# SyncE's order: reading the first sequence's stacks ahead of writing the second sequence's low parts

**Profile.** One profiled execution on the slowest core, in us unless ns is written; L12 is line 12 of the kernel. 1 busy time (PEld: TensorE's weight loads), 2 busy tenths in 40 slices (PEclk: granted clock), 3 DMA queues, 4 the chain that ended last, 5 costly groups with the idle time before them and its releaser, 6 DMA issues.

```text
span 86.2 us, 1979 instructions; the slowest of 8 cores (83.0 to 86.2 us)
## 1 busy us (share of the span) xinstructions
PE 73.5 (85%) x521; PEld 47.7 (55%) x521; DVE 58.6 (68%) x181; ACT 43.4 (50%) x96; POOL 31.1 (36%) x54
## 2 busy tenths in 40 slices
PE   2997489899987979999966599999999699696970
PEld 1335188577745736445522384543878387494860
DVE  3354689976638999978779417426745998986770
ACT  0601178973104988797785465694334345502510
POOL 5430699891000004999999000360000342000000
PEclk9999999999999999999999965999999999999999
DMA  0989959957992000000000000000000000001001
GB/s 3 167 261 282 320 172 242 259 139 145 289 257 65 0 0 0 11 0 0 0 0 0 0 8 0 4 0 0 0 8 0 0 0 0 4 4 61 8 0 61
DMA packets 5099, 5.96 MB, mean 69 GB/s; under 512 B 456, under 2 KB 4168, under 8 KB 5080
## 3 DMA queue, kind: packets, MB, share of 16 engines
q1 hardware_dynamic: 4800, 5.49, 24.2%
q10 hardware_dynamic: 288, 0.34, 1.8%
HBM read 3.99 MB, written 1.84 MB: 68 GB/s over the span
## 4 chain that ended last, share of the span: by engine, by line
PE 52%; DMA 13%; DVE 11%; issue 10%; SPq 7%; ACT 3%; POOL 1%; DVEq 1%; ACTq 0%; POOLq 0%
PE pv_bank L964 10%; PE score_bank L923 9%; DMA x_sb<-x 7%; PE max_bank L909 6%; DMA k_stack<-qk_parts 6%; SPq L348 4%; PE max_bank L826 3%; PE turn_max_bank L949 3%; PE max_bank L1080 2%; PE max_bank L1025 2%; PE max_bank L1009 1%; PE score_bank L1072 1%; PE score_bank L1080 1%; DVE k_masked L648 1%; PE max_bank L1010 1%
## 5 line engine op out<-in xcount | busy, mean ns | idle before, releaser
L686 DVE TENSOR_REDUCE neg_max<-max_bank 128x2 f32<-128x512 f32 x32 | 21.4, 689 | 5.6 <-PE max_bank L909 3.3
L569 ACT ACTIVATE probs<-score_bank 128x512 f32<-128x512 f32 x32 | 18.0, 597 | 7.1 <-PE score_bank L923 6.5
L923 PE MATMUL score_bank<-q_stack,k_stack 128*128 128x256 bf16 x64 | 13.9, 282 | 0.5 <-ACT fbv L542 0.5
L964 PE MATMUL pv_bank<-probs,v_hat 128*32 128x256 f32 x128 | 10.2, 397 | 0.4 <-ACT probs L569 0.4
L909 PE MATMUL max_bank<-k_stack,q_stack 128*128 128x256 bf16 x44 | 10.1, 275 | 0.4 <-DMA k_stack<-qk_parts 0.4
L908 PE MATMUL max_bank<-k_masked,q_direct 128*128 128x256 f32 x40 | 9.5, 384 | 0.4 <-DVE neg_max L686 0.4
L908 PEld LDWEIGHTS max_bank<-k_masked,q_direct 128*128 128x128 f32 x40 | 7.4, 190 | 1.8 <-issue 0.8
L923 PEld LDWEIGHTS score_bank<-q_stack,k_stack 128*128 128x128 bf16 x64 | 5.9, 101 | 3.1 <-issue 2.2
L972 PE MATMUL max_bank<-blank 128*128 128x512 bf16 x15 | 5.5, 537 | 2.2 <-DVE blank L608 1.6
L410 POOL TENSOR_TENSOR rstd_f<-var_eps_f,half_pow 128x2 f32<-128x2 f32 x2 | 1.4, 708 | 15.6 <-DVE var_eps_f L626 15.6
L909 PEld LDWEIGHTS max_bank<-k_stack,q_stack 128*128 128x128 bf16 x44 | 4.1, 97 | 4.7 <-issue 3.9
(11 more groups left out here) (228 smaller groups left out, 150.6 us busy)
## 6 DMA issues: line engine op xcount, KB each, us to landing
w_sb<-w SPq DMA_DIRECT2D x1, 904.0 KB, 9.0
qk_parts<-parts SPq DMA_DIRECT2D x4, 192.0 KB, 2.7
q_stack<-qk_parts SPq DMA_DIRECT2D x2, 384.0 KB
k_stack<-qk_parts SPq DMA_DIRECT2D x4, 192.0 KB
w_sb<-w SPq DMA_DIRECT2D x1, 512.0 KB, 6.8
qk_parts<-parts SPq DMA_DIRECT2D x4, 128.0 KB, 2.7
w_sb<-w ACTq DMA_DIRECT2D x1, 266.0 KB, 6.0
x_sb<-x SPq DMA_DIRECT2D x2, 128.0 KB, 4.3
```

Source lines behind the costliest of these rows:

```text
L569: nc.scalar.activation(probs[:, e % PROBS_RING, :], score_bank[e % RING][:, :], ACT.Exp, scale=SCALE).then_inc(exp_done, 1)
L686: nc.vector.tensor_reduce(neg_max[:, m // GROUP, :, m % GROUP], max_bank[m % RING][:, :].rearrange("p (t s) -> p t s", t=TT), AX.X, ALU.ma ...
L923: return nc.tensor.matmul(score_bank[e % RING][:, tile_of(t, S)], k_stack[n][:, half, j, tile_of(t)], q_stack[n][:, j, :], start=True, sto ...
L964: ins = nc.tensor.matmul(pv_bank[32 * c:32 * c + 32, b * S:(b + 1) * S], v_hat[n][:, t, a, 4 * b + c, :], probs[:, (g * GROUP + c) % PROBS ...
```

**Timings so far.**

| | before |
|---|---|
| time, median of 3 runs | 87.83 us (87.68 to 88.08) |
| time of the profiled execution | 87.78 us |
| its span, slowest core (core 7) | 86.2 us |
| spans of the eight cores | 83.0 to 86.2 us |
| PE, DVE, ACT busy, share of the span | 85%, 68%, 50% |
| chain that ended last: PE, DMA, SPq | 52%, 13%, 7% |
| DMA k_stack<-qk_parts, share of that chain | 6% |
| one read of q_stack, one read of k_stack | 384 KB, 192 KB |

**Task.**

```python
def _L0_attn_ref(x, Wq, bq, Wk, bk, Wv, bv, Wp, bp):      # x is already normalised
    q = heads(Wq, bq); k = heads(Wk, bk); v = heads(Wv, bv)
    att = softmax(einsum('nhsd,nhtd->nhst', q, k) * SCALE)
    y = einsum('nhst,nhtd->nhsd', att, v)
    return einsum('nsd,ed->nse', y, Wp) + bp

x = x + _L0_attn_ref(_layernorm(x), ...)
x = x + _L0_ffn_ref(_layernorm(x), ...)
x = x + _L1_attn_ref(_layernorm(x), ...)                  # linear attention
x = x + _L1_ffn_ref(_layernorm(x), ...)
```

**Change tried.** SyncE issues the last pair of part writes, the low parts of sequence 1, after the reads of sequence 0's stacks and no longer ahead of them. The rest of the program is the same. `stack(0)` starts with the small transfer `ones_for_max(1)`, which moves with it.

```diff
-BESIDE = [("split", 1), ("stack", 0), ("stack", 1), ("pooled", 0), ...
+BESIDE = [("split", 1), ("stack", 1), ("pooled", 0), ...
-BESIDE_AT = (0, 0, 7, 0, 2, 6, 9, 11, 12, 18)
+BESIDE_AT = (0, 7, 0, 2, 6, 9, 11, 12, 18)
...
             def split(n):
...
                 else:
-                    for part in range(1, 3):
-                        write_parts(1, part)
+                    write_parts(1, 1)
+                    stack(0)
+                    write_parts(1, 2)
```

More of the change, by code:

```diff
@@ L84 @@
 PV_AFTER = (2, 4)
-BESIDE = [("split", 1), ("stack", 0), ("stack", 1), ("pooled", 0), ("consts", 0), ("centre", 0), ("centre", 1), ("lowrank", 0),
+BESIDE = [("split", 1), ("stack", 1), ("pooled", 0), ("consts", 0), ("centre", 0), ("centre", 1), ("lowrank", 0),
           ("v", 1), ("scales", 0)]
-BESIDE_AT = (0, 0, 7, 0, 2, 6, 9, 11, 12, 18)
+BESIDE_AT = (0, 7, 0, 2, 6, 9, 11, 12, 18)
 PREP = [("fc_raw", 0), ("fc_raw", 1), ("proj_turn", 0), ("proj_turn", 1), ("centre_fc", 0), ("centre_fc", 1)]
```

**Predicted.** The prediction took TensorE's in-order work from head 10 on to bound the kernel: a wait of some 0.9 us at head 16, less 0.39 gained at head 10, about +0.5 us, gave 88.3 us, range 87.2 to 89.3.

**Outcome.** Faster: a run takes 3.6% less time than it did.

| | before | after |
|---|---|---|
| time, median | 87.75 us (87.56 to 88.08, 4 runs) | 84.78 us (84.04 to 85.41, 4 runs) |
| ratio, 95% interval | | 0.964 (0.955 to 0.973) |
| time of the profiled execution | 87.78 us | 85.41 us |
| its span, slowest core | 86.2 us (core 7) | 83.8 us (core 4) |
| median of the eight spans | 84.4 us | 82.3 us |

A forecast was written before the change was run, and what follows sets the result against it.

The forecast's parts named there:

- first step: At head 10 on core 7: reads of sequence 0's stacks start near 17.3 us, so its 0.39 us wait goes, reaching the end.
- second step: At head 16: low parts written behind the reads land later, sequence 1's stacks come late; a wait of some 0.9 us.
- the step from that wait to the end: From head 16 on, TensorE works in order with the scores behind it, so the wait of some 0.9 us is paid in full.
- The sum: Over the whole kernel: some 0.9 us wait at head 16, less 0.39 gained at head 10, about +0.5 us, giving 88.3 us.

**Why the prediction was wrong.**

Its first step held: by reading the first sequence's stacks earlier head 10 loses its wait, which was 0.4 us on the slowest core and up to 1.2 on others. Its second step held too: written behind the reads, the low parts land later (on core 7 after 3.9 and 4.1 us, 2.2 and 2.5 before), the second sequence's stacks come late, and head 16 waits, 0.9 us by the forecast and 0.35 to 1.6 us on six of the eight cores.

What failed is the step from that wait to the end: "A stall there is paid in full, as the scores stand behind head 16 in TensorE's order." It was not: 0.3 us of it was made up, as ScalarE caught up, and 1.8 us came back some 15 us later, where two other engines no longer held each other up. The sum had no term for that hold, nor for the fall of the clock behind it, though both were in the trace of the kernel before.

**The main cause of the measured 3 us is that a chance meeting of VectorE and GpSimd no longer takes place.** In the kernel before, VectorE's last small subtraction of the maxima met GpSimd's two subtractions of the ternary weights and took 2.6 us and not 0.16, on all eight cores. The transposes that need its outcome came 3.93 us after its start (48.47 less 44.54) and come 2.16 after it now (45.96 less 43.80): 1.77 us. On three cores the clock fell to half for 3.4 us behind this, and the stretch from the end of head 15's exponential to that of head 31 took 17.0 us, where the other five cores took 15.45, 1.55 more.

**How a wait at head 16 prevents the meeting.** GpSimd's work on the ternary weights starts from a sum that VectorE makes at head 18, and reaches its subtractions 13.2 us behind the start of that sum in either kernel (core 1). VectorE's way from the same point to its small subtraction took 13.09 us and takes 12.79 on the cores that wait, 0.3 less. The traces suggest why: ScalarE was a little behind, and uses the pause to catch up. On core 1 head 3's exponential started 0.43 us after the reduction of head 16 before, and 0.10 after it now. So the small subtraction is over before GpSimd begins.

**What shows it.** With the old order of SyncE and one more operation of 0.25 us on GpSimd, the kernel took 85.55 us against 88.5 for the kernel before beside it, a ratio of 0.962, as good as the change (0.964). With the change and two small copies on VectorE ahead of the small subtraction, which were themselves held for 2.7 to 2.9 us beside GpSimd, it took 88.66, no better than before (1.009). With the old order and a pause on TensorE ahead of head 16, filled with blank products, it took 86.47 (0.973), and the small subtraction 0.16 us on all cores. The two cores of the changed kernel that did not wait at head 16 kept the 2.6 us and ended last.

By cores the account closes: the median span went down by 2.1 us (84.4 to 82.3), and that is 0.3 up to head 15's exponential and 1.8 in the stretch behind it (15.45 to 13.66), with the saved wait at head 10 (0.5 us in the mean of the eight cores) and the new one at head 16 (0.7, less the 0.3 that ScalarE made up on six cores) about even. On the slowest core the fall of the clock, 1.55 us, was in the 86.2 of before and is in no core of after.

The Trainium skill, "SBUF — State Buffer", section "Who interferes with whom", says that a VectorE instruction with two inputs in SBUF contends with a GpSimd instruction that reads SBUF, and that one of them then blocks fully. The trace agrees for the meeting: the small subtraction reads `neg_max` and `neg_max_parts`, both in SBUF, beside two GpSimd subtractions that read SBUF, and takes 2.6 us for 0.16; the reciprocals, whose one input is in PSUM, ran beside the first of the two (0.59 us for both). It does not agree for the GpSimd comparison ahead of them, which writes `tern_neg` and reads SBUF as well: it lasts 2.07 us, and inside that time the small subtraction took 0.16 us on the six cores of the changed kernel that wait. There the measurement decides. The section also says that the order of issue decides who blocks. The trace cannot show that here: VectorE's recorded start is 0.07 to 0.11 us ahead of GpSimd's, but its own copies before it end within 0.03 us of GpSimd's start.

Once the meeting is gone, the earlier reads show no gain of their own: with the extra operation on GpSimd, the median of the eight cores' spans is 82.4 to 82.9 us in four runs of the new order and 82.1 to 82.9 in four of the old one, and the best two runs of the new order (85.09 and 85.28 us) lie within those of the old one (84.71 to 86.19). What stays open is which order is worse for the slowest core. With the new order and that same operation a core whose head 16 waited 1.83 us fell to half clock twice, and ended at 89.7 us; with the old order and the pause, a core whose head 10 waited 2.42 us fell too, and ended at 85.6.

**What to carry to other kernels.**

Before trusting that a delay is paid in full, look in the trace for an instruction whose duration is many times that of its kind: a small VectorE operation at 2.6 us among others of 0.16 marked a meeting with GpSimd here, and shifts of 0.2 to 0.3 us between the two engines removed it. Remove it on purpose, by placing GpSimd's long operations away from it (here one small operation ahead of them), rather than by a reordering elsewhere that happens to shift it. And test a gain that lies far from the edit by shifting the two engines alone, with an operation that is not itself held: the copies used here on VectorE were.

**What the runs showed of the hardware.**

- A VectorE subtraction on 8 numbers per partition took 2.58 to 2.63 us beside two GpSimd subtractions of 1.25 us each, and stood over both, with a recorded start 0.07 to 0.11 us ahead of the first. With 0.29 us between the starts it took 0.16, and it took 0.16 beside GpSimd's comparison `tern_neg` (2.07 us, core 1 after), which reads one tile and two columns of scales.
- VectorE's instructions overlap in the profile: the small subtraction's start is recorded at 44.54 us on core 1 before, while the copies ahead of it end at 44.62. So the starts of VectorE and GpSimd, 0.07 to 0.11 us apart, did not tell which came first.
- Casts of the same small shape were held as well: 2.69 us on one core, started 0.17 us ahead of GpSimd's first subtraction and 0.03 us behind a small GpSimd operation before it (46.03, 46.20 and 45.99 us).
- On core 7 before, TensorE had 0.98 us of work in the 1.90 us of the meeting, and 2.5 us later ran at 1.2 GHz for 3.4 us (from 50.0 us). All eight cores were held; on three the clock fell.
